# Four adjacency groups instead of three in the chunk-by-chunk phase of an attention kernel, and the other four in equal halves

## The edit

`EARLY_ADJ` goes from 3 to 4: the chunk-by-chunk phase multiplies four groups, the fourth into the other half of `scores[2]`, and each of its DMA pieces has 512 columns instead of 384. The four later groups are each cut in halves of 12 product pairs. ScalarE copies the sums of groups 0 and 1 to `ax`, VectorE those of 2 and 3. The second score waits for both of VectorE's copies. The semaphore counts, loads and splits follow.

```diff
-EARLY_ADJ = 3
+EARLY_ADJ = 4
-LATER_ADJ = ((3, 0, 24), (4, 0, 12), (4, 12, 24), (5, 0, 14), (5, 14, 24), (6, 0, 12), (6, 12, 24), (7, 0, 24))
+LATER_ADJ = ((4, 0, 12), (4, 12, 24), (5, 0, 12), (5, 12, 24), (6, 0, 12), (6, 12, 24), (7, 0, 12), (7, 12, 24))
-        early_into = (acc[:, 0, :], acc[:, 1, :], scores[2][:, 0, :])
+        early_into = (acc[:, 0, :], acc[:, 1, :], scores[2][:, 0, :], scores[2][:, 1, :])
...
                 if j == 1 and batch == 0:
-                    pe.wait_ge(ax_copied, 1)
+                    pe.wait_ge(ax_copied, 2)
...
                 if first == 0:
-                    pe.wait_ge(ax_copied, group)
+                    pe.wait_ge(early_ax_moved, 2)
+                    pe.wait_ge(ax_copied, group - 2)
                     pe.wait_ge(adj_rounded, n + 1)
...
             for group in range(EARLY_ADJ, EARLY_ADJ + ADJ_BUFS):
                 round_adj(group)
+            for group in range(2):
+                act.wait_ge(ax_ready, group + 1)
+                nc.scalar.activation(ax[:, group, :], early_into[group], ACT.Copy).then_inc(early_ax_moved, 1)
...
-            for group in (2, 0, 1):
+            for group in range(2, EARLY_ADJ):
                 copy_ax(group)
...
-                    pool.wait_ge(ax_copied, groups[-1] + 1)
+                    pool.wait_ge(ax_copied, groups[-1] - 1)
...
-            split_adj(3)
+            split_adj(4)
             split_x(1)
-            split_adj(4)
             split_adj(5)
+            split_adj(6)
             split_x(2)
-            split_adj(6)
+            split_adj(7)
             split_x(3)
-            split_adj(7)
             split_x(4)
+            pool.wait_ge(early_ax_moved, 2)
             divide_ax(0)
```

More of the change, by code:

```diff
@@ L172, in gnn_resnorm_kernel @@
         ax_copied = sem("ax_copied")
+        early_ax_moved = sem("early_ax_moved")
         recip_done = sem("recip_done")
@@ L279, in _ @@
                     load_x(0)
-            load_adj(3)
             load_adj(4)
```

## What the kernel has to compute

```python
Q = einsum('bnc,oc->bno', x, Wq) + bq
K = einsum('bnc,oc->bno', x, Wk) + bk
V = einsum('bnc,oc->bno', x, Wv)
score = softmax(einsum('bnc,bmc->bnm', Q, K), axis=1)
score = einsum('bnm,mc->bnc', score, adj)      # 1024 x 1024 adj
out = einsum('bnm,bmc->bnc', score, V)
return layernorm(x + out)                       # over the 64 channels
```

## Where the time went without the edit

| | |
|---|---|
| time, median of 3 runs | 176.01 us (175.65 to 176.5) |
| the profiled execution's own time | 175.73 us |
| its span | 173.9 us |
| granted TensorE clock | 0.995 |
| busy: TensorE / VectorE / ScalarE / GpSimd | 96% / 73% / 60% / 42% |
| chain that ended last, TensorE's share | 89% |
| of it line 412 (later adj groups) / line 371 (early ones) | 16% / 9% |

### Profiler output for the unedited kernel

The page is one execution under the profiler, slowest core; times in us unless marked ns, Lnnn a source line. Parts: engine busy times, 40 slices in busy tenths (PEclk is TensorE's granted clock), DMA queues, the critical chain, the costliest instruction groups (busy, mean ns, idle before and its releaser), DMA issues.

```text
span 173.9 us, 3112 instructions
## 1 busy us (share of the span) xinstructions
PE 166.8 (96%) x1176; PEld 105.3 (61%) x1176; DVE 127.8 (73%) x256; ACT 104.6 (60%) x180; POOL 72.3 (42%) x66
## 2 busy tenths in 40 slices
PE   7899999999999999999999999999999999999970
PEld 7687879988787887444555554455564444343560
DVE  1579266888798894858869969987996899345554
ACT  4676507587798752877765877786586597012221
POOL 0799980542705420031040644190073046818143
PEclk9999999999999999999999999999999999999998
DMA  5999591600240052225007024402601101121111
GB/s 155 353 389 409 150 308 44 157 4 0 54 129 4 13 114 77 104 50 131 4 11 170 0 75 140 90 2 91 156 0 60 60 4 61 62 67 53 64 62 60
DMA packets 9343, 17.11 MB, mean 98 GB/s; under 512 B 1264, under 2 KB 2672, under 8 KB 9328
## 3 DMA queue, kind: packets, MB, share of 16 engines
q1 hardware_dynamic: 9328, 16.91, 31.7%
HBM read 10.62 MB, written 2.10 MB: 73 GB/s over the span
## 4 chain that ended last, share of the span: by engine, by line
PE 89%; DVE 3%; ACT 2%; DMA 2%; SPq 1%; issue 1%; DVEq 0%; ACTq 0%
PE acc L427 28%; PE scores L358 26%; PE acc L412 16%; PE acc L371 6%; PE acc L454 4%; PE acc L438 3%; PE scores L320 3%; PE scores L371 3%; DMA x_nodes<-xn 2%; ACT probs L530 2%; DVE stats L732 1%; DVE ax L624 1%; DVE neg_max L629 1%; PE scores L438 1%; SPq L244 0%
## 5 line engine op out<-in xcount | busy, mean ns | idle before, releaser
L530 ACT ACTIVATE probs<-scores,neg_max 128x1024 f32<-128x1024 f32 x64 | 71.4, 1116 | 39.2 <-DVE neg_max L629 39.2
L629 DVE TENSOR_REDUCE neg_max<-scores 128x1 f32<-128x1024 f32 x64 | 75.0, 1215 | 12.3 <-PE scores L358 12.3
L427 PE MATMUL acc<-probs,ax_scaled 128*64 128x512 f32 x224 | 51.5, 597 | 0.0
L427 PEld LDWEIGHTS acc<-probs,ax_scaled 128*64 128x64 f32 x224 | 14.9, 136 | 26.3 <-issue 25.9
L802 POOL TENSOR_TENSOR ax_scaled<-ax,recip 128x512 f32<-128x512 f32 (+2 forms) x8 | 7.5, 936 | 47.7 <-DVE recip L646 38.4
L358 PE MATMUL scores<-qk_high,k_high 64*128 64x512 f32 x64 | 27.0, 422 | 0.1
L358 PE MATMUL scores<-qk_high 64*128 64x512 f32 x64 | 27.0, 422 | 0.0
L358 PE MATMUL scores<-qk_high,k_low 64*128 64x512 f32 x64 | 24.9, 389 | 0.0
L358 PE MATMUL scores<-qk_high,qk_low 64*128 64x512 f32 x64 | 24.9, 389 | 0.0
L358 PE MATMUL scores<-qk_low,qk_high 64*128 64x512 f32 x64 | 24.9, 389 | 0.0
L358 PE MATMUL scores<-qk_low,k_high 64*128 64x512 f32 x64 | 24.9, 388 | 0.0
(11 more groups left out here) (80 smaller groups left out, 252.4 us busy)
## 6 DMA issues: line engine op xcount, KB each, us to landing
adj_raw<-adjT SPq DMA_DIRECT2D x5, 512.0 KB, 6.4
x_nodes<-xn SPq DMA_DIRECT2D x8, 256.0 KB, 4.7
x_half<-xT SPq DMA_DIRECT2D x8, 256.0 KB, 3.2
k_high<-qk_high SPq DMA_DIRECT2D x16, 128.0 KB, 2.3
k_low<-qk_low SPq DMA_DIRECT2D x16, 128.0 KB, 2.3
x_own<-x_rows SPq DMA_DIRECT2D x8, 256.0 KB, 2.6
out<-normed SPq DMA_DIRECT2D x7, 256.0 KB, 2.0
early_raw<-adj_early SPq DMA_DIRECT2D x8, 192.0 KB, 4.5
```

What stands on the lines that cost most here:

```text
L427: last = nc.tensor.matmul(acc[rows(h), b % 2, :], ax_scaled[:, b % 2, j, :], probs[:, b % HEAD, j, h * BANK:(h + 1) * BANK], start=(j == 0 ...
L530: nc.scalar.activation(probs[:, par, j, :], buffer_of(j)[:, :, :].rearrange("p h m -> p (h m)"), ACT.Exp, bias=neg_max[:, par, j:j + 1], a ...
L629: nc.vector.tensor_reduce(neg_max[:, batch % HEAD, j:j + 1], buffer_of(j)[:, :, :].rearrange("p h m -> p (h m)"), AX_X, ALU.max, negate=Tr ...
```

## Timing with the edit

Change in run time: +0.85%.

The changed kernel takes 177.52 us, median of 7 runs (176.76 to 177.99), against 176.01 us for the kernel before (7 runs): ratio 1.0085, 95% interval 1.0067 to 1.0104. It is slower by about 1.5 us. Its profiled execution took 177.46 us, its span is 175.7 us (173.9 before).

The account below looks back on a forecast made before the run. TensorE was taken to bound the kernel where the change acts, with 89% of the chain of waits. The sum was 176.0 + 5.3 - 5.5 + 0.2 = 176.0 us, range 175.0 to 177.3.

Parts of the forecast that it names:

- a fourth group in the early phase: Early phase: 24 more product pairs cost 5.44 us, less a little pause filled, so plus 5.3 us.
- a group less in the later stage of adj products: Batch 0: group 3 leaves it, saving the 5.47 us that a later adj group fills on TensorE.
- one tight gap: Batch 0's first gap: splits ready at 5.8 us, TensorE wants them for score 3 at 5.65; 0.2 us lost.
- The two products more in chunk 0: Early phase: the fourth group's first products partly fill TensorE's 0.55 us pause before 6.97.
- how much later the second chunk arrives: Early phase: 128 KB more land ahead of ScalarE's second xn chunk, at 299 GB/s about 0.4 us.
- ScalarE's two copies: Batch 0's first gap: they fit into the 6.84 us that ScalarE idled before its first exp.
- The end of the stage: Behind group 7's last product: unchanged, the same copy, maxima and three exps hold the next score until 73.59.
- The rival named in the prediction: VectorE and ScalarE never catch up between bursts; eight gaps each add 0.2 us, 177.6 us; slower by over 0.5%: 0.23.

## Looking back

### Why the prediction was wrong

The prediction added up three terms to no change: a fourth group in the early phase, a group less in the later stage of adj products, and one tight gap there. The two spans differ by 1.8 us: against the forecast the early phase took 0.2 us too much, the adj stage 1.05, and 0.5 came at the end of the program.

**The price of the fourth group in the early phase.** Forecast plus 5.3 us, measured plus 5.52: the phase from chunk 1 (the second of the eight chunks in which adj and x arrive) to the first scores grew by 4.98 us, 22 products at 0.226, and chunk 1 began 0.54 us later (7.51 against 6.97). The two products more in chunk 0 did run inside TensorE's idle time, as forecast; what was mis-sized is how much later the second chunk arrives, forecast at 0.4 us. The five other traces with four early groups begin chunk 1 between 7.35 and 8.23 us. The reason given, 128 KB more ahead of it, was wrong: the kernel before with exactly these bytes added begins chunk 1 at 6.94 and takes as long as without them (ratio 0.9999, 0.9981 to 1.0016), and the changed kernel with them taken away still begins it at 7.35. That the forecast of this term comes within 0.2 us is in part luck. Why the second chunk lands later is open; that the later, wider pieces share the DMA engines with it was not tried.

**What the adj stage pays back: the main cause.** Forecast minus 5.47 for a group less and plus 0.2 for one tight gap; measured minus 4.22. The group's work did leave the stage. The failed step is that half groups would part the bursts of scores at no cost but in the first gap: two further waits appeared, of 0.7 and 0.44 us, and together they are the main cause of the measured 1.5 us. With both taken away (GpSimd splits x of batch 2 ahead of adj group 6, group 7 is cut 14 and 10 instead of 12 and 12) the stage became 0.80 us shorter, and the kernel took 176.85 us, ratio 1.0029 (1.0013 to 1.0046) instead of 1.0085 (1.0067 to 1.0104): by the ratios about 1.0 of the 1.5 us. Its stage is 5.02 us shorter than that of the kernel before, where 5.27 had been forecast; the early phase and the end, which these two edits don't touch, keep their extra time.

*The first wait* is on GpSimd, an engine that the prediction did not look at. It rounds and splits the x of each batch (`x_high`, `x_low`) and makes the low part of each adj group (`adj_low`); TensorE's projection of a batch reads the split x. Timelines, first the kernel before, then the changed kernel:

```profile
32.34 2.39 POOL L774 TENSOR_TENSOR adj_low<-adj_raw,adj_high 128x1024 fp32r<-128x1024 f32 x1 [6.86 <-ACT adj_high L510]
34.68 0.61 POOL L789 CAST x_high<-x_half 128x512 fp32r<-128x512 f32 x1
35.37 1.29 POOL L791 TENSOR_TENSOR x_low<-x_half,x_high 128x512 fp32r<-128x512 f32 x1
...
41.27 0.39 PE L320 MATMUL scores<-x_high,w_qk_high 64*128 64x512 f32 x2
```

```profile
39.22 1.05 ACT L511 ACTIVATE adj_high<-adj_raw 128x1024 fp32r<-128x1024 f32 x1
...
40.35 2.40 POOL L778 TENSOR_TENSOR adj_low<-adj_raw,adj_high 128x1024 fp32r<-128x1024 f32 x1 [11.70 <-ACT adj_high L511]
...
43.38 1.28 POOL L795 TENSOR_TENSOR x_low<-x_half,x_high 128x512 fp32r<-128x512 f32 x1
...
44.76 0.50 PE L320 MATMUL scores<-x_high,w_qk_high 64*128 64x512 f32 x2 [0.54 <-issue]
```

The third group of the later ones can be rounded only when the first one's products are done, since there are two buffers. That first group was whole in the first gap and ended at 31.1 us; cut in halves it ends a burst later, at 38.8. GpSimd sat idle for 11.70 us until that rounding was done, and x of batch 2 stood behind it, although its data was there: with the order swapped GpSimd starts on it at 30.55 us and is done before 32.6. In the changed kernel the split x was ready at 44.66 us, where TensorE wanted it at 44.07, and the projection began at 44.76; before, it had been ready 4.6 us early. The row calls the wait "issue": the profile found no releaser for it, and only the end of GpSimd's x_low beside it and the run with the order swapped name it. The Trainium skill ("PSUM — Partial Sum Buffer", section "Engine vs sequencer instructions") states that the queues of ScalarE, VectorE and GpSimd are strict FIFO; the trace agrees: the cast of x (42.69) came only behind the adj split at 40.35, for which GpSimd had idled 11.70 us, and with the order swapped the same cast ran at 30.55. Swapping the two removed the pause, but gave 0.45 us and not the 0.7 by which the projection moved: 0.25 us turned into a longer wait for the exps in the last burst of batch 1 (2.40 us instead of 2.15).

*The second wait* is on the copy of group 6. Cut evenly, its last half ends right before batch 2's first burst, so VectorE copies it (58.84, 1.23 us) before the first maximum, exp, roundings and splits follow, and score 3, wanted at 64.07, starts at 64.51. In the kernel before, group 6 ended one burst later, and its copy came after the splits:

```profile
58.99 1.41 DVE L615 SCALAR_TENSOR_TENSOR qk_low<-scores,weights,qk_high 128x512 fp32r<-128x512 f32 x2 [0.41 <-ACT qk_high L517]
...
60.31 1.21 DVE L624 TENSOR_REDUCE ax<-acc 128x512 f32<-128x1024 f32 x1
```

Two product pairs more in the gap filled the wait: with that alone the kernel took 177.06 us and its stage 0.43 us less.

**The first gap.** Forecast 0.2 us lost. The first exp came 2.34 us after the first scores and the splits ended at 34.36; score 3 began at 34.41, and the burst took 2.22 us against 2.04. The 0.2 us holds in size. Only 0.05 us of it are the wait itself; the first products after it took 0.50 us where the others take 0.39, which makes up most of the rest. ScalarE's two copies fit into its idle time, as forecast (5.38 us idle ahead of them, 1.82 behind). With VectorE making all four, the kernel took 178.44 us (ratio 1.0127 against 1.0085) and its stage 0.89 us more, because VectorE's first maximum came 1.2 us later.

**The end of the stage.** Forecast unchanged, and it is: from the last product of group 7 the same copy, maximum and three exps lead to the next scores 6.0 us later in both traces (67.59 to 73.59, 68.90 to 74.89), and VectorE's idle before that copy shrank from 2.70 to 1.06 us without effect.

**A term that was not in the sum.** From VectorE's last instruction to the end of the span are 2.9 us instead of 2.4. It is 0.5 us of the 1.8 between the two spans, and its cause is open; the traces show SyncE's last store issued later (see the section on the hardware).

**The rival named in the prediction**, that VectorE and ScalarE never catch up and each of eight gaps costs 0.2 us, came close in time (177.6) and not in mechanism: TensorE's loss sits in two gaps (bursts of 2.84 and 2.62 us against 2.04 and 2.07), the others differ by 0.2 at most, some in favour of the changed kernel. The given-back 0.25 us shows, though, that little more was to be won there.

### What to carry to other kernels

When work is moved out of a stage, write down for each engine's queue what each entry waits for and when that now happens. Here an entry that could run (GpSimd's split of x) stood behind one whose buffer came free a burst later, and a third engine, TensorE, paid for it. Work put between dependent bursts hides the chain behind a burst (here copy, maximum, exp, roundings, splits) only where that chain fits into it, so it is better cut by what stands on that chain than evenly: 14 and 10 product pairs instead of 12 and 12 brought 0.43 us. A nearly equal busy sum before and after says nothing on this: TensorE's changed by 0.6 us, the time by 1.5.

### What the runs showed of the hardware

The end of the program costs 0.5 to 0.7 us more in every trace with four early groups. These are SyncE's last two stores and the queue that fetches instructions from 170 us on, first of the kernel before (where no such packet moves after 170 us), then of the changed kernel:

```profile
171.38 0.81 SPq L305 DMA_DIRECT2D out<-y  x2
```

```profile
q14 instruction: 1, 0.01, 0.4%
...
172.69 1.09 SPq L305 DMA_DIRECT2D out<-y  x2
```

Issuing the two stores takes 1.09 us instead of 0.81 (the second is issued 0.76 us after the first, at 173.45, instead of 0.38), one packet of instructions moves near them, and the span ends 2.9 to 3.1 us after VectorE's last instruction instead of 2.4. It is so in six of six traces with four early groups and in neither of the two with three, where the packet moves at 169.1 us, ahead of the stores. In the changed kernel it moves only at 174.1 us, after the second store has been issued, so its transfer is not what the store waited for. That the shorter program (3058 instructions against 3112) moves a fetch to this point, and that the fetch delays the store, is a guess that was not tested.

The landing of the first transfers did not follow their bytes: with 128 KB more ahead of it in the kernel before, the second chunk was in use at 6.94 us instead of 6.97, and with four early groups it came anywhere from 7.35 to 8.23, one profiled execution to a kernel.

ScalarE copies a 128x512 sum out of PSUM faster than VectorE: two copies took 1.09 us on ScalarE and 1.29 us on VectorE in the changed kernel:

```profile
28.22 1.09 ACT L556 ACTIVATE ax<-acc 128x512 f32<-128x512 f32 x2 [5.38 <-PE acc L371]
...
28.67 1.29 DVE L627 COPY ax<-scores 128x512 f32<-128x512 f32 x2 [6.86 <-PE scores L371]
```

The Trainium skill ("VectorE: DVE Perf Modes", section "The TRN2 errata — SBUF-src ops pay a fixed extra latency per instruction") gives 172 cycles plus one per element at 1.2 GHz for ScalarE and 120 plus one per element at 0.96 GHz for VectorE from PSUM to SBUF (without a perf-mode factor), by which an estimate for 512 elements is 0.57 and 0.66 us each. The trace agrees in order and nearly in size: one copy lasts 0.59 and 0.69 us, and half a pair's time, as the second begins before the first has ended, is 0.55 and 0.65.
